# Moving the centring of the last attention tile group to ScalarE, reordering the steps around it, and dropping TensorE's filler matmuls

## The edit

All of it acts on the tail between about 217 and 264 us. The subtraction of the mean from the last group's attention rows (four VectorE operations) becomes four ScalarE activations with the negated mean as bias, placed behind `norm4_columns(0)` in ScalarE's program; VectorE writes the negated mean and waits for `a_centered` before `scales`. The branches for the last group inside the slot loop are never taken, since that group is handled in the tail. On VectorE `top_expert(2)` moves ahead of `state_turn(1)`, `att_quant(last)` moves ahead of the first two expert tiles, `gate_tables` ahead of `state_re(2)`, and `state_angle(2)` from behind the first `slot_gate` to ahead of it. On TensorE all 48 filler matmuls go, and the second `expert_rows` tile of the last group moves ahead of `slot_tables`; on ScalarE the first `expert_rows` copy moves ahead of `table_rows(0)`.

```diff
--- before.py
+++ after.py
@@ -256,8 +256,8 @@
         v_logit_gap, v_norm3_in, v_norm4_in, v_columns_read, v_hot, v_row, v_src = (
             sem(n) for n in "v_logit_gap v_norm3_in v_norm4_in v_columns_read v_hot v_row v_src".split())
         v_kept, v_ffn_added, v_ranked = (sem(n) for n in "v_kept v_ffn_added v_ranked".split())
-        v_norm1_in, v_att_scale, a_norm1, a_att_quant, a_in_quant, a_norm2 = (
-            sem(n) for n in "v_norm1_in v_att_scale a_norm1 a_att_quant a_in_quant a_norm2".split())
+        v_norm1_in, v_att_scale, a_norm1, a_att_quant, a_in_quant, a_norm2, v_center, a_centered = (
+            sem(n) for n in "v_norm1_in v_att_scale a_norm1 a_att_quant a_in_quant a_norm2 v_center a_centered".split())
         p_abs_sum, p_ternaryT, p_layer1, p_layer2, p_batch_in, p_xqT = (
             sem(n) for n in "p_abs_sum p_ternaryT p_layer1 p_layer2 p_batch_in p_xqT".split())
         p_qkv, p_scores, p_values, p_batch_att, p_oqT, p_proj = (
@@ -606,6 +606,15 @@
                 wait(act, p_proj, TS * i)
                 a.activation(oqT[:].rearrange("p c n -> p (c n)"), bank[3].bitcast(BF16), ACT.Copy).then_inc(a_oqT, 1)
 
+            def centered(i):
+
+                if i < 3:
+                    return
+                act.wait_ge(v_center, i - 2)
+                for t in range(TS):
+                    r = a.activation(O[i % 2][:, t, :], O[i % 2][:, t, :], ACT.Identity, bias=SD["st"][:, t, 1:2])
+                r.then_inc(a_centered, 1)
+
             def att_quant(i):
 
                 act.wait_ge(v_att_scale, i + 1)
@@ -672,6 +681,7 @@
                     r.then_inc(a_norm1, 1)
                     att_quant(iD)
                 elif iD is not None:
+                    centered(iD)
                     att_quant(iD)
                 if iN is not None and (iN <= 1):
                     gate_exp(iN)
@@ -770,6 +780,7 @@
             norm(SR, 0, X4[0], v_norm4_in, a_norm4)
             act.wait_ge(d_vp, 16 * BT * TS * STEPS)
             norm4_columns(0)
+            centered(STEPS - 1)
             att_quant(STEPS - 1)
             act.wait_ge(p_values, BT * STEPS)
             norm(SR, 1, X4[1], v_norm4_in, a_norm4)
@@ -784,8 +795,9 @@
             act.wait_ge(v_state_re, 2)
             act.wait_ge(g_input_im, 2)
             a.activation(xT3, banks(4), ACT.Copy).then_inc(a_norm3T, 1)
+            expert_rows(STEPS - 1, range(0, 1))
             table_rows(0)
-            expert_rows(STEPS - 1)
+            expert_rows(STEPS - 1, range(1, TS))
 
             def last_norm3():
                 act.wait_ge(d_xs[0], 16)
@@ -1138,14 +1150,10 @@
                 ln(v.tensor_tensor(rg[:, 5, :], rg[:, 4, :], rg[:, 2, :], ALU.mult))
                 own()
 
-            def expert_part(i, tiles):
-
-                return [ln(v.scalar_tensor_tensor(H[:, TS * i + t_, :], EO[:, t_, 0:DM], rg[:, 5, t_:t_ + 1],
-                                                  H[:, TS * i + t_, :], ALU.mult, ALU.add)) for t_ in tiles]
-
-            def expert_sum(i, added=()):
-
-                added = list(added) + expert_part(i, range(len(added), TS - 1))
+            def expert_sum(i):
+
+                added = [ln(v.scalar_tensor_tensor(H[:, TS * i + t_, :], EO[:, t_, 0:DM], rg[:, 5, t_:t_ + 1],
+                                                   H[:, TS * i + t_, :], ALU.mult, ALU.add)) for t_ in range(TS - 1)]
                 t_ = TS - 1
                 v.scalar_tensor_tensor(H[:, TS * i + t_, :], EO[:, t_, 0:DM], rg[:, 5, t_:t_ + 1], H[:, TS * i + t_, :],
                                        ALU.mult, ALU.add).then_inc(v_ffn_added, 1)
@@ -1159,11 +1167,6 @@
 
             def state_re(i):
 
-                state_re_in(i)
-                state_re_scan(i)
-
-            def state_re_in(i):
-
                 uRs = uR[i % 2]
                 dve.wait_ge(a_norm3T, i + 1)
                 wait(dve, p_ssm_rows, i - 1)
@@ -1171,10 +1174,6 @@
                 own()
                 for c in range(CH):
                     ln(v.tensor_scalar(cbl(uRs)[:, c, :, 0], cbl(uRs)[:, c, :, 0], t[18][:, c:c + 1], None, ALU.add))
-
-            def state_re_scan(i):
-
-                uRs = uR[i % 2]
                 own()
                 v.tensor_tensor_scan(uRs, RT, uRs, 0.0, ALU.mult, ALU.add).then_inc(v_state_re, 1)
 
@@ -1256,6 +1255,9 @@
                                            ).then_inc(v_norm1_in, 1)
                 own(var)
                 ask(v.tensor_scalar(SD["bve"][:], e2, 0.0, EPS, ALU.max, ALU.add))
+                if i >= 3:
+                    v.tensor_scalar(SD["st"][:, :, 1], mu, -1.0, None, ALU.mult).then_inc(v_center, 1)
+                    return
                 for t_ in range(TS):
                     ln(v.tensor_scalar(O[i % 2][:, t_, :], O[i % 2][:, t_, :], mu[:, t_:t_ + 1], None, ALU.subtract))
 
@@ -1346,8 +1348,9 @@
                 together = iB is not None and iD is not None
                 if iD is not None:
                     att_center(iD, inputs=together)
-                    own()
-                    scales(SD, Oi[:], [(3, 1.0)], v_att_scale)
+                    if iD < 3:
+                        own()
+                        scales(SD, Oi[:], [(3, 1.0)], v_att_scale)
                 elif iB is not None:
                     batch_var()
 
@@ -1357,6 +1360,9 @@
 
                 if iC is not None:
                     minus_max_pair(iC, 0)
+                if iD is not None and iD >= 3:
+                    dve.wait_ge(a_centered, iD - 2)
+                    scales(SD, Oi[:], [(3, 1.0)], v_att_scale)
                 if iD is not None and not together:
                     att_quant(iD)
 
@@ -1736,20 +1742,19 @@
             last = STEPS - 1
             state_im(1)
             ssm_added(0, SR, [banks(4)])
+            top_expert(2)
             state_turn(1)
-            top_expert(2)
             answered()
             minus_mean(SR, v_norm4_in)
             att_center(last)
             ssm_added(1, SR, [banks(4)])
-            own()
+            dve.wait_ge(a_centered, last - 2)
             scales(SD, O[last % 2][:], [(3, 1.0)], v_att_scale, later=1)
             answered()
             minus_mean(SR, v_norm4_in)
             expert_gate(2, bank[6])
-            added = expert_part(2, range(2))
             att_quant(last)
-            expert_sum(2, added)
+            expert_sum(2)
             att_added(last)
             answered(later=1)
             minus_mean(SE, v_norm3_in)
@@ -1762,11 +1767,11 @@
             full_experts(0, 0, FULL_EARLY)
             dve.wait_ge(p_table, 1)
             token_of(bank[3], 0, FULL_EARLY)
-            state_re_in(2)
             gate_tables(0, EARLY, FULL_EARLY)
-            state_re_scan(2)
+            state_re(2)
             top_expert(3)
             state_im(2)
+            state_angle(2)
 
             def slot_gate(j, u):
                 dve.wait_ge(a_silu, j + 1)
@@ -1776,7 +1781,6 @@
             for j in range(FULL):
                 slot_gate(j, j % 2)
                 if j == 0:
-                    state_angle(2)
                     state_sum(2)
                     slot_gates(0, 0, FULL_EARLY, bank[1])
                     used_blocks()
@@ -2187,43 +2191,30 @@
                                   start=(t == 0 and k == 0), stop=(t == tiles - 1 and k == 1))
                 last.then_inc(p_gate_table, 1)
 
-            def keep_busy(n, z):
-
-                for _ in range(n):
-                    mm(z, ident_b[:], bias3[:].rearrange("p a d -> p (a d)"), start=True, stop=True)
-
             last = STEPS - 1
             pe.wait_ge(v_att_rows, STEPS)
             state_rows(0, bank[4:6])
             att_mean(last)
             pe.wait_ge(a_expert, TS * last)
-            keep_busy(10, bank[2])
-            pe.wait_ge(v_ssm_added, 1)
-            keep_busy(10, bank[2])
             places0(2, bank[6])
             pe.wait_ge(v_ssm_added, 1)
             state_rows(1, bank[4:6])
             pe.wait_ge(a_norm3T, 2)
             pe.wait_ge(a_norm2T, last)
             norm4_columns(0, bank[0:2])
-            keep_busy(4, bank[2])
             logits(0, bank[2])
-            keep_busy(12, bank[7])
             att_columns(last)
             norm4_columns(1, bank[0:2])
             pe.wait_ge(v_kept, 3)
             att_proj(last)
             logits(1, bank[2][:, E * TS:])
             pe.wait_ge(v_ssm_added, 2)
-            keep_busy(8, bank[4])
             norm3_columns(2, bank[4:6])
             places2(0, 0, EARLY, 1, bank[2])
             norm2_columns(last)
-            pe.wait_ge(v_att_added, STEPS)
-            keep_busy(4, bank[6])
-            expert_rows(last, range(0, 1))
+            expert_rows(last, range(0, 2))
             slot_tables(0, EARLY, FULL_EARLY, bank[3])
-            expert_rows(last, range(1, TS))
+            expert_rows(last, range(2, TS))
             pe.wait_ge(a_norm2T, STEPS)
             pe.wait_ge(a_norm3T, 3)
             pe.wait_ge(v_slot_expert, 1)
```

## The program it belongs to

```python
h = tok(x)                                   # patches -> 2-layer MLP
h = h + attn0(layernorm(h))                  # ternary weights, rows quantized to 8 bits
h = h + expert0(layernorm(h))                # top-1 of 8, capacity 100, one shared expert matrix
h = h + ssm(layernorm(h))                    # complex decaying convolution along a sequence
h = h + experts1(layernorm(h))               # top-2 of 8, silu(x W1) * (x W2) @ W3

def _bitlinear(x, w):                        # used four times in attn0, the last time for w_o
    mu = jnp.mean(x, axis=(1, 2), keepdims=True)
    var = jnp.var(x, axis=(1, 2), keepdims=True)
    x_norm = (x - mu) * jax.lax.rsqrt(var + EPS)
    return _act_quant(x_norm) @ _weight_quant(w).T

def _act_quant(x):
    scale = 127.0 / jnp.clip(jnp.max(jnp.abs(x), axis=-1, keepdims=True), 1e-05)
    y = jnp.clip(jnp.round(x * scale), -128.0, 127.0) / scale
    return x + jax.lax.stop_gradient(y - x)
```

## The kernel as it stood

| | |
|---|---|
| median of three runs | 512.6 us (512.46 to 512.82) |
| the profiled execution's own time | 512.82 us |
| its span in the profile | 511.0 us |
| TensorE matmuls busy | 434.7 us (85%) |
| VectorE busy | 288.4 us (56%) |
| ScalarE busy | 206.0 us (40%) |
| GpSimd busy | 163.0 us (32%) |
| chain that ended last | TensorE 66%, VectorE 19%, issue 5%, ScalarE 4%, DMA 4% |
| mean granted TensorE clock | 0.952 of full speed |

### Its profile

How to read it: one execution, slowest core, us unless ns; L and a number is a source line. 1 busy time by engine, 2 the same in 40 slices (tenths; PEclk the granted TensorE clock), 3 DMA queues, 4 the chain that set the end, 5 groups by cost and what they waited for, 6 DMA issues and landing times.

```text
span 511.0 us, 9246 instructions
## 1 busy us (share of the span) xinstructions
PE 434.7 (85%) x3339; PEld 278.8 (55%) x3340; DVE 288.4 (56%) x841; ACT 206.0 (40%) x385; POOL 163.0 (32%) x140
## 2 busy tenths in 40 slices
PE   0599999798767664778789999999999999999991
PEld 0245556456464553645456666676666666566661
DVE  0598978686769989999995568347411111111110
ACT  1224643463477333325435642444233233233230
POOL 6051010010101213542235446352545442554322
PEclk9999999999868876899899999999999999999998
DMA  9999210037037100553013413152323225323311
GB/s 176 253 211 206 44 42 3 9 115 252 13 92 273 36 12 1 185 193 118 10 43 82 78 28 51 33 125 32 51 42 48 53 42 185 51 51 51 42 21 21
DMA packets 36102, 43.14 MB, mean 84 GB/s; under 512 B 5216, under 2 KB 30560, under 8 KB 35904
## 3 DMA queue, kind: packets, MB, share of 16 engines
q1 hardware_dynamic: 26384, 32.14, 22.5%
q0 software_dynamic: 7488, 10.23, 12.8%
q10 hardware_dynamic: 2192, 0.27, 0.5%
HBM read 30.96 MB, written 11.53 MB: 83 GB/s over the span
## 4 chain that ended last, share of the span: by engine, by line
PE 66%; DVE 19%; issue 5%; ACT 4%; DMA 4%; SPq 1%; POOLq 0%; DVEq 0%; ACTq 0%
PE psum L2252 26%; PE psum L2271 13%; PE psum L1874 8%; PE psum L2262 3%; DMA KT<-in_L_attn_w_o_dram 3%; PE psum L1900 2%; PE psum L1888 2%; PE psum L2242 2%; PE psum L1918 2%; DVE st_att L1032 1%; PE psum L2011 1%; PE psum L2013 1%; DVE H L1274 1%; DVE M2s L907 1%; DVE Eb L1072 1%
## 5 line engine op out<-in xcount | busy, mean ns | idle before, releaser
L1774 DVE TENSOR_TENSOR QT<-QT,psum 128x512 f32<-128x512 f32 x39 | 26.8, 687 | 137.2 <-PE psum L2252 137.1
L1874 PE MATMUL psum<-M2s,M1s 128*128 128x512 f32 x128 | 61.8, 629 | 19.5 <-DMA M1s<-in_L_tok_W_dram 18.5
L2271 PE MATMUL psum<-M3s,KT 128*128 x312 | 74.1, 381 | 1.2 <-ACT KT L823 0.8
L2252 PE MATMUL psum<-M1s,KT 128*128 x156 | 74.0, 597 | 1.1 <-issue 0.6
L2252 PE MATMUL psum<-M2s,KT 128*128 x156 | 73.3, 593 | 0.0
L2271 PEld LDWEIGHTS psum<-M3s,KT 128*128 128x128 f32 x312 | 58.7, 190 | 21.9 <-issue 16.0
L834 ACT ACTIVATE O<-psum,gate_slot 128x256 f32<-128x256 f32 x39 | 18.5, 474 | 106.5 <-PE psum L2271 106.5
L504 POOL DMA_INDIRECT KT<-mixture_rows_in,src_i x39 | 41.7, 1069 | 34.2 <-issue 19.7
L2252 PEld LDWEIGHTS psum<-M2s,KT 128*128 128x128 f32 x156 | 29.7, 191 | 37.2 <-issue 37.2
L1874 PEld LDWEIGHTS psum<-M2s,M1s 128*128 128x128 f32 x128 | 24.2, 199 | 45.0 <-issue 26.0
L531 POOL DMA_INDIRECT mixture_rows_out<-O,src_i x17 | 30.9, 1815 | 32.9 <-ACT O L834 12.3
(11 more groups left out here) (406 smaller groups left out, 736.0 us busy)
## 6 DMA issues: line engine op xcount, KB each, us to landing
M3s<-in_x_dram SPq DMA_DIRECT2D x4, 1024.0 KB, 10.5
M3s<-in_L_ffn_W_dram SPq DMA_DIRECT2D x1, 4096.0 KB, 14.3
M2s<-in_L_ffn_W_dram SPq DMA_DIRECT2D x1, 4096.0 KB, 16.3
M1s<-in_L_ffn_W_dram SPq DMA_DIRECT2D x1, 4096.0 KB, 13.9
M3s<-in_x_dram SPq DMA_DIRECT2D x4, 992.0 KB, 14.2
M1s<-vtok SPq DMA_DIRECT2D x64, 34.0 KB, 1.9
mixture_rows_out<-H SPq DMA_DIRECT2D x4, 512.0 KB, 4.7
M1s<-in_L_tok_W_dram SPq DMA_DIRECT2D x2, 512.0 KB, 14.0
```

The lines of the kernel that those rows point to most:

```text
L1774: v.tensor_tensor(sil[:, u, :], sil[:, u, :], bank[3], ALU.mult).then_inc(v_gated, 1)
L1874: last = mm(bank[6 + c], W1s[:, r, P * c:P * (c + 1)], xr[:, i % 2, r].rearrange("p b l -> p (b l)"), start=(n == 0), stop=(n == STRIDE - 1))
L2252: last = mm(z, xrT[:, u, c, :], w[:, bass.ds(e, 1), c, :].rearrange("p a h -> p (a h)"), start=(c == 0), stop=(c == CH - 1))
L2271: last = mm(bank[6][:, 0:DM], actT[:, u, c, :], M3s[:, bass.ds(e, 1), c, :].rearrange("p a d -> p (a d)"), start=(c == 0), stop=(c == HC - 1))
```

## On the chip

Change in run time: +1.4%.

The changed kernel takes 519.66 us (median, 519.11 to 519.74), the kernel before 512.53 us: 7.1 us slower, ratio 1.0137 with a 95% interval of 1.0119 to 1.0154. The forecast was slower, 516.7 us, and its range ended at 518.8.

A forecast was written before the change was run, and what follows sets the result against it. The prediction took VectorE as the limit in the tail, with ScalarE and TensorE handing it work. Centring, state products, earlier expert rows and clock summed as 512.6 + 1.2 + 2.4 - 0.2 + 0.7 = 516.7 us, between 515.0 and 518.8.

The forecast's parts named there:

- The fillers: TensorE in the tail: removing the filler matmuls saves nothing, and a lower granted clock for longer adds an estimated 0.7 us.
- The earlier expert tile as something given back: Ahead of the first slot gate: the earlier expert rows give back about 0.2 us.
- The centring costs and doesn't save: Tail: VectorE waits for the centring on ScalarE; reduction starts 0.8 us late, attention sum about 1.2 us late.
- The two state products ahead of the first gate: VectorE ahead of the first slot gate: two state operations of about 1.2 us each delay it by 2.4 us.
- A delay of the first gate added to the end one for one: From the second slot on TensorE runs without gaps, so the first slot gate's delay reaches the end in full.
- The way to the other side: First slot: up matmuls decide the gate, state operations fit idle time, VectorE keeps 1.1 us: 511.7 us; chance of faster 0.05.

## Looking back

### Why the prediction was wrong in size and right in direction

The main cause of the 7.1 us is that VectorE comes 7.05 us late to the first slot gate (its multiplication of what the first block's up matmuls made), and the largest part of that is TensorE's clock: without the 48 filler matmuls the token numbers (those of the rows to gather for the first blocks) came 3.3 us later than with them. With the fillers alone put back the changed kernel took 516.85 us instead of 519.66, and its second gate (the same step of the second block) came 2.47 us earlier. With the two state products, the second expert tile and the order of state product and gate tables put back as well, the second gate came another 3.22 us earlier and the kernel took 514.43 us; its ratio to the kernel before was then 1.0016 to 1.0050. What is left, 1.1 to 1.3 us in the traces, is the centring on ScalarE.

In the changed kernel itself VectorE waits for nothing between the token numbers and the first gate, so its 7.05 us can be added up from three pieces: counted from VectorE's state scan at about 217 us, the token numbers come at 33.30 us in the kernel before, at 34.85 (1.6 later) with the centring alone moved and at 38.19 (3.3 later still) in the changed kernel, and the two state products ahead of the gate take 2.5 us; the rest of the way to the gate is 0.3 us shorter. The slow up matmuls of the first slot ended 0.4 us before that gate and cost nothing there.

What the clock does to a short piece, the eight projection matmuls in the kernel before and in the changed one:

```profile
236.56 1.03 PE L1990 MATMUL psum<-WT,oqT 128*128 128x256 bf16 x8 [0.56 <-ACT oqT L607]
...
238.12 1.92 PE L1994 MATMUL psum<-WT,oqT 128*128 128x256 bf16 x8
```

- **The fillers: the step that failed.** The prediction gave their removal 0.7 us. It was 3.3 us at the token numbers and 2.5 at the gates of the changed kernel, where putting them back uncovers 0.8 us of waiting for the slow up matmuls, and 2.4 at the second gate of the kernel before. The fillers delay nothing, as was said; but without them the granted clock was 0.50 from 236 to 254 us, and each short piece that another engine waits for took longer: the eight projection matmuls 1.92 us instead of 1.03, the eight transposes ahead of the last group's first experts 1.95 instead of 1.15, the first expert tile's first pair 1.25 instead of 0.71. Such pieces stand one behind another on the path to the token numbers.
- **The earlier expert tile as something given back: wrong.** It was booked as a gain of 0.2 us. In the changed kernel it was in the way of the slot tables: two tiles at half speed ran from 250.0 to 254.1 us, and VectorE waited 1.32 us for the token numbers. In the traces with the fillers, or with only one tile ahead of the tables, it didn't wait there. So of the 3.3 us above, about 1.3 need both the low clock and the tile; no run put the tile back in the changed kernel without its fillers. The tile also leaves the very stretch in which TensorE has only the arrival of the first rows to wait for: the gap ahead of the first slot was 3.1 to 3.3 us with it and 2.3 with the tile put back.
- **The centring costs and doesn't save: right, and so was its size.** The prediction had VectorE's reduction start 0.8 us late and the attention sum 1.2 us late. With the centring alone moved the trace shows 0.73 and 1.49 us, and 1.11 us at the second slot gate. ScalarE came to it only behind a copy for the routing to the second experts, and its 1.69 us were longer than the 1.13 that left VectorE. In the changed kernel the two were 1.55 and 2.73 us late; with the fillers put back 0.74 and 1.51, so the rest was the clock again. In whole times the centring alone took 515.14 us against 512.53, ratio 1.0028 to 1.0081, more than the trace shows; what more the other executions lost wasn't traced.
- **The two state products ahead of the first gate: right for the first gate.** The prediction took 2.4 us for them. With them moved alone in the kernel before, the first gate was late by 2.49 us.
- **A delay of the first gate added to the end one for one: it held in the changed kernel, and not in general.** There the first gate was 7.05 us late, the second 6.98 and the end of the span 7.3. With the products alone moved in the kernel before, the second gate was 3.96 us late and the kernel took 516.87 us: TensorE waited for the first gate with nothing to do, 3.44 us, and did the next slot's first matmuls at nearly half speed (3.43 us for four instead of 1.98). In the changed kernel with fillers, expert tile and gather order put back, which has TensorE on time as well, the products cost 4.2 us from the token numbers to the second gate (519.31 us with them ahead of the first gate, 514.43 with them behind it). The changed kernel was spared this: its TensorE was late too, waited only 0.90 us for the first gate and did the next matmuls in 1.98 us. That was luck, as the prediction had no term for it.
- **The terms aren't independent.** In the changed kernel with its fillers back the slow up matmuls of the first slot and VectorE's state products were late side by side. Putting back the products alone, or the expert tile alone, moved the second gate by only 0.9 and 0.8 us, and neither was clear of noise in whole times. Making TensorE punctual while VectorE stayed late put the second gate 1.3 to 2.2 us later, of which 0.3 arose ahead of the token numbers. A sum of terms, as the prediction made it, can't show that.
- **The way to the other side** supposed that the up matmuls, not VectorE, decide when the first gate starts. In the changed kernel they didn't, by 0.4 us. Where they did, with the fillers back, their clock was low, and that made the kernel slower, not faster. Nor did VectorE keep the 1.1 us of the centring.

That the clock follows TensorE's activity is what the Trainium skill says in "TensorE: Matmul & The Clock Gate", section "What's actually happening": the throttled state is the default and activity releases it. The traces here agree: between 242 and 254 us 0.50 without fillers and 1.00 with them put back, and slow matmuls behind idle stretches of 2.3 to 3.5 us, but not behind one of 1.67 us. The same idle stretch may not always cost: three of ten executions with the products moved alone took 513.5 to 514.0 us, at a mean clock of 0.951 to 0.955 and not 0.940 to 0.948; that they kept their clock behind the gate is likely, but they weren't traced.

### What to carry to other kernels

Matmuls that compute nothing can be worth their place where TensorE is lightly loaded and other engines wait for its short pieces; before they are taken out, read the granted clock of that stretch, and price every short TensorE piece on the path at half speed. Work that is moved ahead of a handover to TensorE costs its own length and can, once TensorE has stood idle, cost the slower matmuls behind it too (2.49 us became 3.96 here). Two delays on two engines that meet at the same handover hide one another, so one must be put back with the other to see its price. Work moved to a less busy engine gains only if that engine is free at that moment, so look at what stands ahead of it in its program and not at its share of busy time.

### What else the runs showed of the hardware

GpSimd's gather of the first rows took 1.31 us in the kernel before and 1.95 us in the changed one: 1.30 or 1.31 in all six kernels with VectorE's old order behind the token numbers, and 1.95 in all four with the new one. Timeline of the kernel before:

```profile
250.90 1.22 DVE L1170 TENSOR_TENSOR ktok<-xT,Wr 128x1024 f32<-128x1024 f32 x1
...
251.91 1.31 POOL L504 DMA_INDIRECT KT<-mixture_rows_in,src_i  x1 [10.17 <-DVE src_i L1679]
```

and of the changed kernel with the fillers put back:

```profile
252.44 1.22 DVE L1173 TENSOR_TENSOR ktok<-xT,Wr 128x1024 f32<-128x1024 f32 x1
...
252.81 1.95 POOL L504 DMA_INDIRECT KT<-mixture_rows_in,src_i  x1 [10.18 <-DVE src_i L1685]
```

In both the gather ends 1.10 us after VectorE's product does (253.22 after 252.12, 254.76 after 253.66), as if it got to work only then. The Trainium skill, "SBUF — State Buffer", section "Who interferes with whom", says that a VectorE instruction with two inputs in SBUF contends with a GpSimd instruction that reads SBUF; these rows fit that. In the changed kernel with the fillers and the expert tile put back, the first up matmuls started 6.18 us behind the token numbers, and 5.53 us once VectorE's old order was put back as well.

The other thing is how far one kernel's executions on one chip lie apart: 7.4 us in the kernel before without its fillers (513.36 us at a mean clock of 0.930 to 520.78 at 0.907), and 6.5 us with the centring alone moved (512.31 at 0.954 to 518.79 at 0.938). The slow ones had the lower mean clock; where in the kernel it fell was not traced. What decides in which execution the clock falls stays open, and so does why a gap of 2.32 us brought slow matmuls and one of 1.67 us didn't: each was seen in single profiles.
